# Even and odd states of a selective scan in different memories, and a product written in place

### What is the reference?

```python
def _selective_scan(u, delta, A, Bm, Cm, Dp):
    def step(h, inp):
        d_t, u_t, b_t, c_t = inp
        dA = jnp.exp(d_t[..., None] * A)
        h = dA * h + (d_t * u_t)[..., None] * b_t[:, None, :]
        y = jnp.einsum('ben,bn->be', h, c_t)
        return (h, y)
    ...
    _, ys = jax.lax.scan(step, h0, xs)
    return ys.transpose(1, 0, 2) + u * Dp
z = x @ W_in + b_in
xc, xr = (z[..., :E], z[..., E:])
xr = silu(xr)
...                       # xc: causal convolution of 4 taps, then silu
proj = xc @ x_proj_w      # gives dt, Bm, Cm
delta = jax.nn.softplus(dt @ dt_proj_w + dt_bias)
A = -jnp.exp(A_log)
y = _selective_scan(xc, delta, A, Bm, Cm, D_param)
y = y * xr
return y @ W_out + b_out
```

### What does the change do?

The state gets two buffers: even states stay in PSUM, odd states go to SBUF. The scan of state n waits for the read of state n - 2 instead of n - 1. The SBUF for it is the former `y` buffer: the product of `y_ps` and the residual gate is written over the gate, TensorE reads it there, VectorE no longer waits for the last projection ahead of that product, and GpSimd's residual gate waits for the projection of the group two before, where it waited for the gate of y.

```diff
-        y = sb("s_y", [128, halves, GT])
+        state_odd = sb("s_state_odd", [128, halves, GT])
...
-        state = ps("s_state_ps", [128, halves, GT])
+        state_even = ps("s_state_ps", [128, halves, GT])
+        state = (state_even, state_odd)
...
             def gate_res(g, s):
                 pool.wait_ge(res_open.sem, res_open.at(g, 1))
                 if behind(g, 2):
-                    pool.wait_ge(y_ready.sem, y_ready.at(g - 1, 0))
+                    pool.wait_ge(o_ready.sem, o_ready.at(g - 2, 1))
...
             def scan_state(g, s, n):
                 dve.wait_ge(driven.sem, driven.at(g, n + 1))
-                if n or behind(g, 1):
-                    dve.wait_ge(read_out.sem, read_out.at(g, n))
+                if n >= 2:
+                    dve.wait_ge(read_out.sem, read_out.at(g, n - 1))
+                elif behind(g, 1):
+                    dve.wait_ge(read_out.sem, read_out.at(g - 1, states + n - 1))
                 for h in range(halves):
                     dve.wait_ge(decay_ready.sem, decay_ready.at(g, 2 * n + h + 1))
-                    nc.vector.tensor_tensor_scan(state[:, h, :], decay[:, h, :, :].rearrange("p b t -> p (b t)"),
+                    nc.vector.tensor_tensor_scan(state[n % 2][:, h, :], decay[:, h, :, :].rearrange("p b t -> p (b t)"),
...
-                nc.vector.tensor_tensor(read[:, n % deep, :, :], state[:, :, :],
+                nc.vector.tensor_tensor(read[:, n % deep, :, :], state[n % 2][:, :, :],
...
             def gate_y(g, s):
                 dve.wait_ge(summed.sem, summed.at(g, states))
                 dve.wait_ge(res_ready.sem, res_ready.at(g, 1))
-                if behind(g, 1):
-                    dve.wait_ge(o_ready.sem, o_ready.at(g, 0))
-                nc.vector.tensor_tensor(y[:, :, :], y_ps[:, :, :], res_gate[:, s, :, :],
+                nc.vector.tensor_tensor(res_gate[:, s, :, :], y_ps[:, :, :], res_gate[:, s, :, :],
                                         ALU.mult).then_inc(y_ready.sem, 1)
...
-                        last = nc.tensor.matmul(f1_ps[:, j * 128:(j + 1) * 128], y[:, m, j * 128:(j + 1) * 128],
+                        last = nc.tensor.matmul(f1_ps[:, j * 128:(j + 1) * 128], res_gate[:, s, m, j * 128:(j + 1) * 128],
```

### Where does the old version spend its time?

How to read it: one execution, slowest core, us unless ns; L and a number is a source line. 1 busy time by engine, 2 the same in 40 slices (tenths; PEclk the granted TensorE clock), 3 DMA queues, 4 the chain that set the end, 5 groups by cost and what they waited for, 6 DMA issues and landing times. The chain is left out here.

```text
span 3610.7 us, 59429 instructions
## 1 busy us (share of the span) xinstructions
PE 2805.1 (78%) x18105; PEld 1782.6 (49%) x18120; DVE 2699.3 (75%) x4271; ACT 1633.0 (45%) x3062; POOL 1903.0 (53%) x1697
## 2 busy tenths in 40 slices
PE   4767777879878817777876877759999999999455
PEld 3435555555545512332332333228888888887222
DVE  3768888745533336988988989987787888887787
ACT  3546666633222216555555555532333333333565
POOL 1216777646545547777777777742333333333344
PEclk9988999978999968989989899999999999999555
DMA  5701000001144434333333333310000000000000
GB/s 184 327 2 23 17 17 17 10 24 36 35 127 135 120 93 164 130 121 125 131 127 117 139 120 125 145 59 4 3 3 3 3 3 3 3 3 2 9 17 21
DMA packets 136956, 248.05 MB, mean 69 GB/s; under 512 B 50017, under 2 KB 104822, under 8 KB 116226
## 3 DMA queue, kind: packets, MB, share of 16 engines
q1 hardware_dynamic: 121392, 223.49, 18.4%
q0 software_dynamic: 9088, 16.94, 1.4%
q10 hardware_dynamic: 6354, 6.27, 0.6%
HBM read 189.34 MB, written 59.13 MB: 69 GB/s over the span
## 5 line engine op out<-in xcount | busy, mean ns | idle before, releaser
L1753 POOL TENSOR_TENSOR s_drive<-s_du,s_b_sb 128x1024 f32<-128x1024 f32 x256 | 602.0, 2354 | 281.8 <-DVE s_state_ps L1979 281.6
L1979 DVE TENSOR_TENSOR_SCAN s_state_ps<-s_decay_ps,s_drive 128x512 f32<-128x512 f32 x512 | 600.3, 1218 | 118.0 <-ACT s_decay_ps L1886 55.0
L2092 PE MATMUL s_y_ps<-s_read,w_ident 128*128 128x512 f32 x1024 | 527.1, 646 | 196.7 <-DVE s_read L1993 196.3
L1886 ACT ACTIVATE s_decay_ps<-s_delta,neg_rate 128x508 f32<-128x508 f32 x512 | 348.1, 686 | 388.4 <-DVE s_state_ps L1979 388.2
L2092 PEld LDWEIGHTS s_y_ps<-s_read,w_ident 128*128 128x128 f32 x1024 | 193.9, 202 | 512.5 <-DVE s_read L1993 307.3
L2307 ACT ACTIVATE c_pT<-c_turn_ps 77x512 f32<-77x512 f32 x256 | 151.0, 591 | 483.9 <-PE c_turn_ps L2497 483.9
L1993 DVE TENSOR_TENSOR s_read<-s_state_ps,s_c_sb 128x1024 f32<-128x1024 f32 x256 | 313.5, 1225 | 12.7 <-DVE s_state_ps L1979 1.4
L2276 POOL TENSOR_TENSOR c_p<-c_p,c_norm 128x1232 f32<-128x1232 f32 x64 | 147.0, 2296 | 325.7 <-DVE c_norm L2389 325.7
L1372 POOL DMA_INDIRECT m_y_scratch<-e_y,e_index x156 | 152.6, 978 | 132.2 <-DVE e_index L1406 60.2
L697 ACT ACTIVATE b_pT<-b_turn_ps 77x512 f32<-77x512 f32 x256 | 145.0, 590 | 117.9 <-PE b_turn_ps L822 117.9
L631 POOL TENSOR_TENSOR b_p<-b_p,b_top 128x1232 f32<-128x1232 f32 x64 | 143.9, 2248 | 93.8 <-DVE b_top L754 93.8
(11 more groups left out here) (367 smaller groups left out, 6733.3 us busy)
## 6 DMA issues: line engine op xcount, KB each, us to landing
s_b_sb<-s_bc_scratch SPq DMA_DIRECT2D x64, 1024.0 KB, 4.7
s_c_sb<-s_bc_scratch SPq DMA_DIRECT2D x64, 1024.0 KB, 4.7
m_rows_scratch<-fill SPq DMA_DIRECT2D x33, 1040.0 KB, 26.3
e_w<-in_m_we_dram SPq DMA_DIRECT2D x39, 384.0 KB
e_xg<-m_rows_scratch SPq DMA_DIRECT2D x39, 260.0 KB
k_y<-m_y_scratch SPq DMA_DIRECT2D x32, 256.0 KB, 3.7
x<-in_x_dram SPq DMA_DIRECT2D x16, 256.0 KB, 2.8
out_dram<-q_result SPq DMA_DIRECT2D x16, 256.0 KB, 2.3
```

The source lines that it names most:

```text
L1753: nc.gpsimd.tensor_tensor(drive[:, n % 2, :, :], du[:, s, :, :], b_sb[:, n, :].unsqueeze(1).broadcast_to([128, halves, GT]), ALU.mult).the ...
L1886: nc.scalar.activation(decay[:, m, :, 1:], delta[:, s, m, :].rearrange("p (b t) -> p b t", t=T)[:, :, 1:], ACT.Exp, scale=core.neg_rate[:, ...
L1979: nc.vector.tensor_tensor_scan(state[:, h, :], decay[:, h, :, :].rearrange("p b t -> p (b t)"), drive[:, n % 2, h, :], 0.0, ALU.mult, ALU. ...
L2092: last = nc.tensor.matmul(y_ps[:, m, :], core.ident[:, :], read[:, n % deep, m, :], start=False, stop=(n == states - 1))
```

### How long did it take before?

| | before |
|---|---|
| median of 3 runs | 3618.74 us (3608.78 to 3625.28) |
| profiled execution | 3612.5 us, span 3610.7 us |
| VectorE, GpSimd, TensorE, ScalarE busy | 75%, 53%, 78%, 45% of the span |
| scans of the layer, first to last start | 1380.9 to 2419.7 us |
| 512 scans of 128x512 | 600.3 us busy, 118.0 us idle before them, 28.2 of it until the read was done |
| 256 reads of 128x1024 (line 1993) | 313.5 us busy |
| 256 drive products on GpSimd (line 1753) | 602.0 us busy, 2354 ns each |
| 16 gates of y (line 2003) | 19.5 us busy |
| matmul of the output projection (line 2106) | 275 ns median |
| merge stage: GpSimd product (line 1512), VectorE add (line 1520) | 1260 ns and 693 ns median |

### What was predicted before the run?

The prediction took VectorE as the bound of the state-space stage. It set 5.3 us lost against 3.9 us gained in a group, 1.4 us x 16 = 22 us slower, giving 3638 us, range 3575 to 3715.

### What happened to the run time?

The edit cost 1.2% of the run time.

The changed kernel takes 3663.7 us, the kernel before 3624.4 us (medians of 10 runs each). The medians stand 39 us apart; the ratio is 1.0115 (1.0099 to 1.0131), or 42 us. The predicted 3638 us stood 19 us above the median of before that was known then, 3618.7 us.

What follows compares the result with a forecast made beforehand.

Steps and rivals of the forecast that it cites:

- The gain of the freed scan: State-space stage: scans freed from VectorE's read save 0.24 to 0.29 us in 14 of 16 steps, 54 to 65 us.
- The shut-out between VectorE and GpSimd: Odd reads (two SBUF inputs) and GpSimd products collide; GpSimd pays about 1.2 us every second step, 10 us a group.
- Who comes first in a quiet step: In a quiet state-space step VectorE's odd read starts 0.05 us ahead of GpSimd's product, so GpSimd waits.
- The loss near state 3: 2.5 us a group lost near state 3, where GpSimd's residual gate also waits until TensorE has projected the previous group.
- The loss near states 11 to 13: 2.5 to 3 us a group lost near states 11 to 13, where delta and its product squeeze in.
- The sum: State-space stage, per group: 5.3 us lost against 3.9 us gained, 1.4 us x 16 = 22 us slower.

### Why was the prediction right in direction and too small in size?

**The cause.** The kernel became slower because GpSimd's products now come late, for two reasons, and together they cost twice what VectorE gains. First, an odd read has both inputs in SBUF, and such a read and a product on GpSimd shut each other out. Second, GpSimd's residual gate behind state 3 now waits until TensorE has projected the group before, and the product behind the gate waits with it.

All parts can be added along one path from the kernel before. Its first point is the changed kernel with the second factor of the odd reads taken from PSUM (which leaves out the multiplication by C for odd states), with the residual gate moved behind state 6 and with one more satisfied wait per even state on VectorE. It measured 0.9803 of the time before. Of this 0.0081 is an effect at the end of the loop over groups, an idle time of VectorE that this further wait removes: alone it took the changed kernel from 1.0115 to 1.0034. What is left, 1.2% or 42 us, is what a scan freed from the read ahead of it is worth, if the idle time is worth as much in the kernel before, whose trace has as much of it (29.0 us against 29.1 us). Giving the odd reads their two SBUF inputs back costs 1.4% or 49 us (0.9803 to 0.9939). Putting the residual gate back behind state 3 costs 0.95% or 34 us more (to 1.0034). Without the further wait it is 1.0115, the changed kernel. By the intervals each of these parts is uncertain by 8 to 10 us; the stretch of the layer in the single traces gives 36 us gained, then 52 and 30 us lost, and 31 us for the end of the loop.

**What weighs most depends on the order.** With the gate left behind state 3, one SBUF input for the odd reads took 2.3% or 83 us off (1.0034 to 0.9804), and the gate's place then made no difference (0.9804 against 0.9803). On the other hand the gate's wait alone, put into the kernel before, where no read is shut out, cost 1.13%, as much as the whole change; in its trace 37 us stand behind state 3, where the scan waits for the product behind the gate, and 18 us behind state 7, where TensorE's clock was low more often. But only the shut-out undoes the gain by itself: with the residual gate behind state 6, where it waits for nothing, the changed kernel still took 1.0031 of the time before, while with the gate's wait and without the shut-out it took 0.9804, of which 0.0081 is the end of the loop. The two costs meet at one place: behind state 3 a step went from 3.77 to 6.88 us, 50 us over 16 groups, where the whole stage lost 48 us net.

**The gain of the freed scan** was put at 0.24 to 0.29 us in 14 of 16 steps (a step runs from the start of one read to the start of the next), 54 to 65 us. The size per step was right: 3.77 became 3.50 us in a step where nothing else stands in the way, a free one. The count was not: behind states 7 and 9 nothing is gained, since VectorE waits there for ScalarE's decay (24 waits and 63.7 us in the whole layer, of which a single one at the start is 45.9 us), and behind state 15 only half. With the steps of states 1, 3, 11 and 12 counted as free ones of 3.50 us, 2.9 us a group are gained, 46 us, where the sum took 3.9 us.

**The shut-out between VectorE and GpSimd** was forecast from the merge stage, where a VectorE add with both inputs in SBUF takes 1.74 us instead of 0.67 us when GpSimd is at work, and it holds. Odd reads last up to 3.39 us, and products up to 3.41 us, where 1.23 and 2.35 us do. In a quiet step, where the read starts first, the product takes 3.40 us, 1.05 us more; the prediction took 1.2. With one SBUF input for the odd reads both vanish (1.223 and 2.390 us at most). The Trainium skill's page "SBUF — State Buffer", section "SBUF: two separate sides", says that of a VectorE operation with two SBUF inputs and a GpSimd operation that reads SBUF, the one that starts first holds the shared pair of ports for its whole instruction, and the other waits. The trace agrees: a read that began 0.21 us behind a product of 2.35 us took 3.22 us, where 2.14 us of waiting and 1.22 us alone would make 3.36.

**Who comes first in a quiet step** was taken from a single step of the kernel before, where VectorE led by 0.05 us. Behind the gate of y in six of the odd-numbered groups (counted from 0) GpSimd leads by 0.04 us, and the odd read sits out a whole product. Timeline of the changed kernel:

```profile
1880.66 2.35 POOL L1754 TENSOR_TENSOR s_drive<-s_du,s_b_sb 128x1024 f32<-128x1024 f32 x1 [2.46 <-DVE s_state_odd L1982]
1880.70 3.38 DVE L1996 TENSOR_TENSOR s_read<-s_state_odd,s_c_sb 128x1024 f32<-128x1024 f32 x1
```

That is 0.8 us a group behind state 1, 13 us in all, which the sum did not have. The trace before shows the same lead of 0.04 us at the same place, so it could have been read there:

```profile
1847.40 2.35 POOL L1753 TENSOR_TENSOR s_drive<-s_du,s_b_sb 128x1024 f32<-128x1024 f32 x1 [2.50 <-DVE s_state_ps L1979]
1847.44 1.23 DVE L1993 TENSOR_TENSOR s_read<-s_state_ps,s_c_sb 128x1024 f32<-128x1024 f32 x1
```

**The loss near state 3** was put at 2.5 us; it is 6.88 - 3.50 = 3.4 us. The prediction gave this term without a working, so no step inside it can be named; what the runs show is its two parts. The wait alone, with one SBUF input for the odd reads, makes the step 5.27 us, 1.8 us more than a free one. The other 1.6 us come with the shut-out, and in part with TensorE's clock, which was low less often in that run. In eight of the 14 groups that have the wait the residual gate starts 0.14 to 0.21 us ahead of the odd read of state 3; the read then takes 3.2 to 3.3 us and the step 7.84 to 7.99 us. In the other six the gate starts 1.5 us or more ahead, and the step takes 6.22 to 6.64 us.

Where the gate falls depends on TensorE. It works through the skip product (`u` times D) first, which waits until the gate of y is done, and in the group at 1943 us the projection ends 10.2 us after the gate of y starts. A timeline by windows shows the clock there (PE, PEld, DVE, ACT, POOL busy, PEclk, DMA share, GB/s):

```profile
1943.00:1945.10 2.10, 0.00 (x0) 0.00 (x0) 2.10 (x3) 0.30 (x1) 2.10 (x2) 1.00 0.61 254
1945.10:1948.80 3.70, 3.69 (x5) 1.69 (x6) 3.67 (x4) 1.89 (x3) 3.48 (x2) 0.54 0.00 0
```

TensorE idles for 2.31 us, and then the granted clock is 0.54, which is the lower level of 1.2 GHz for nearly all of the window: the skip product takes 3.67 us. At the higher level, 2.4 GHz, it takes 1.98 us. With one SBUF input for the odd reads, where nothing else disturbs, the step behind state 3 took 6.7 us in the two groups with a slow skip product (3.50 us) and 5.25 to 5.34 us in the other twelve. Late in the changed kernel two groups in a row took 7.84 us with a skip product of 3.60 us and 6.22 us with one of 1.98 us. But the clock is not the only thing that moves the gate: in the first group with the wait the skip product took 1.99 us and the step 7.99 us, since there the odd read of state 1 had sat out a product.

**The loss near states 11 to 13** was put at 2.5 to 3 us; it is 0.48 + 1.13 = 1.6 us over a free step of 3.50 us. The mechanism was right and the term too large.

**The sum** was 5.3 us lost and 3.9 us gained in a group. Measured against a free step, the losses were 0.8 (state 1), 3.4 (state 3) and 1.6 us (states 11 and 12), 5.8 us. The gain was 2.9 us. So the balance of a group is about 3.0 us and not 1.4: 1.0 us of the miss is gain counted too high, 0.5 us loss counted too low. That the losses came out so close, 5.8 us for 5.3, is luck: one place was missing (0.8 us), one was 0.9 us too small and one 0.9 to 1.4 us too large. Over 16 groups 22 us became 48 us in the traces and 39 us in the medians. The sum itself would give 3641 us; the forecast of 3638 us stands 3 us under it, and both left out what the clock of TensorE does.

### What carries over to other kernels?

Before a buffer moves from PSUM to SBUF, look who else reads it together with SBUF data on VectorE and what GpSimd does at that time; one move bought some 42 us of earlier starts and lost some 49 us to products and reads that shut each other out. When a buffer is shared to make room, list every wait that moves with it: here the residual gate came to stand behind three pieces of TensorE's work, and three states later in GpSimd's program it would have stood behind none. And a control run that adds nothing but one satisfied wait is worth its time: without it 29 us of an unrelated effect would have been booked on the shut-out.

### What was not expected of the hardware?

At the end of the loop over groups VectorE stands for 5.5 to 6.0 us with nothing to wait for that the profile shows, in the kernel before (29.0 us, 5 times) and in the changed one (29.1 us, 5 times). One more long satisfied wait per even state in VectorE's program removed it in all four kernels that had it, and the time of the changed kernel fell from ratio 1.0115 to 1.0034. The wait was not put into the kernel before. The Trainium skill's page "Runtime: NRT & Kernel Launch", section "Instruction fetch mechanics", says that a taken branch whose target is outside the window of instructions at hand makes the engine stop until they are fetched. An idle time at the branch back fits that rule, and the pages of the profile show the traffic. Their part 3 has, for the changed kernel and then for the same kernel with the further wait (packets, MB, share of 16 engines):

```profile
q14 instruction: 80, 0.66, 0.1%
q14 instruction: 56, 0.45, 0.0%
```

It is 80 packets in all four kernels that have the idle time and 55 or 56 in the four that have not. In the changed kernel two of these packets fall into the stretch from 1867 to 1873.5 us, which holds one such idle time of 5.81 us. Why a program with more instructions fetches less, no run here shows.

The granted clock of TensorE moves the time at second hand. A skip product of 3.67 us at the low level delays the projection, the projection GpSimd, and GpSimd the scan. It was not foreseen that the residual gate would hang on it. The 2.3 us without work ahead of that product do not settle the clock: with one SBUF input for the odd reads TensorE stood just as long, 2.2 to 2.7 us, and the product took 1.98 or 1.99 us in 12 of the 14 groups that have the wait. A second place hangs on the clock as well: behind state 7 VectorE waits for a decay that ScalarE writes after TensorE's projection of delta. In the same run the step there took 5.9 to 6.9 us in the five groups with that projection at the low level (3.78 us) and 3.5 to 3.6 us in the others (1.98 us).
